# Order of the four VectorE operations between the scores and the exponentials in a local-attention step

## Chip, core and metric

The kernel is one program on one NeuronCore of a Trainium2 chip. The metric is the time of one execution on the device, in microseconds (us). TensorE (PE), VectorE (DVE), ScalarE (ACT), GpSimd (POOL) and SyncE (SP) each work through their own list of instructions in order and meet at semaphores. The order of each list is written out by hand in the kernel; there is no scheduler.

## What is computed

The input is two sequences of 1024 tokens with 128 values each. A gated linear attention layer comes first, then a feed-forward part that is itself a transformer of two layers; each layer has local attention with 8 heads of 64 values and windows of 64 tokens, and a gated GELU block. The part that the change touches is the softmax in this local attention:

```python
sim = jnp.einsum('bhwid,bhwjd->bhwij', bq, bk)          # scores: own window and the one before
i = bt[:, :, None]
j = btk[:, None, :]
mask = (i < j) | (i > j + WINDOW) | (j == -1)
sim = jnp.where(mask, -jnp.finfo(sim.dtype).max, sim)
attn = jax.nn.softmax(sim, axis=-1)                     # row maximum, subtraction, exp, division
out = jnp.einsum('bhwij,bhwjd->bhwid', attn, bv)
...
for l in range(DEPTH):                                  # DEPTH = 2
    x = _layer(x, wqkv[l], q_scale[l], k_scale[l], wo[l], ln_g[l], ln_b[l], w1[l], b1[l], w2[l], b2[l])
```

## The kernel before

The 2 x 1024 tokens are 16 tiles of 128 tokens (NT = 16), numbered so that even tiles belong to one sequence and odd tiles to the other. The program has four kinds of stretch: the recurrent stage (the gated linear attention, up to about 90 us of the trace, with the first three attention tiles worked into its end), the attention of layer 0, the gated GELU block, the attention of layer 1 and its GELU block, and the final normalisation.

Attention is a software pipeline. Step k runs a different stage of several tiles, and every engine has its own function `attn_step(k, par)` that lists what it does in the step. `staged(fn, k, par, lag, ...)` calls `fn` for tile k + lag and leaves it out where that tile does not exist. `iterate` runs the steps: k = 3 to 13 in layer 0 (`FREE_TILE` is 3; tiles 0 to 2 stand in the handwritten list of the recurrent stage) and k = 0 to 13 in layer 1, so 11 + 14 = 25 steps. Tiles 14 and 15 of each layer are in `drain`, and the tiles 0 to 2 of layer 0 in `recurrent_stage_and_first_tiles`; in both the four operations are written out separately and the change does not touch them.

In a step, the path of tile k through the engines is this:

- PE, `scores`: 4 matmuls that lay down the mask and 32 that add the products, into two PSUM banks `p_sc` (one for the even heads, called half 0, one for the odd heads, half 1). Its semaphore `sc_done` rises after the last one.
- DVE, `row_max(n, par, a)` (L2159): for half a, the negated maximum of each row, from 128x512 PSUM values to 4 columns of `neg_max`. It raises `max_ready`.
- DVE, `subtract_max(n, par, a)` (L2166): scores plus `neg_max`, from PSUM into `probs` in SBUF. It waits for `max_ready` to reach 2N + a + 1, thus for the maximum of its own half, and raises `sub_ready`.
- ACT, `exponentials(n, par, a)` (L1497): exp in place on half a of `probs`. It waits for `sub_ready` of its half, and raises `p_ready`. In ACT's list the two stand one behind the other, between the copies of `h_t` (L1462, L1463) and the copy of `qk_t` (L1489); then come the copy of `probs_t` (L1513) and the squares `sq` (L1470).
- PE, `transpose_probs` (L1051): 8 transposes of half 0 and 8 of half 1, which overwrite `p_sc`. All of it waits for both subtractions (`sub_ready` 2N + 2), and each half also for its own exponentials.
- PE then runs `project_o` of tile k - 1, `project_v` of tile k + 1, `transpose_z` of tile k - 3 (L1099), `weigh_values` of tile k, and the `scores` of tile k + 1, in this order.

DVE's list in a step is: `normalise_o` of tile k - 1 (`o_n`, L2186), the four operations on tile k, `rotate` of tile k + 2 (two products of 128x1024, L2131, waiting for PE's `project_qk`), `add_attention` (`middle`, L2193), `stats_z` and `aggregate_z` (L2200, L2206), `sum_squares` (`ss`, L2139, waiting for ACT's squares), `row_reciprocals` (L2179) and `bound_squares` (L2148). PE's `transpose_o` waits for `o_n`. POOL adds the two rotated products (L476) and scales them (L485).

Of the kernel before, what the change touches and what calls it, by code (L numbers as in the profile page):

```python
# [24 lines left out]
def build_program(nc, x, Wq, Wk, Wv, Wg, Wgk1, Wgk2, bgk2, Wo, rms_w,  # L25
# [26 lines left out]
    with ctx:  # L52
# [168 lines left out]
        def staged(fn, k, parity, lag, *args):  # L221

            n = k + lag
            if isinstance(n, int) and not 0 <= n < NT:
                return
            fn(n, (parity + lag) % 2, *args)
# [1641 lines left out]
        def _(dve):  # L1868
# [249 lines left out]
            for l in range(DEPTH):  # L2118
# [89 lines left out]
                def attn_step(k, par):  # L2208
                    staged(normalise_o, k, par, -1)
                    staged(row_max, k, par, 0, 0)  # L2210
                    staged(row_max, k, par, 0, 1)
                    staged(subtract_max, k, par, 0, 0)
                    staged(subtract_max, k, par, 0, 1)
                    staged(rotate, k, par, 2)
                    staged(add_attention, k, par, -1)
                    staged(stats_z, k, par, -2)
                    staged(aggregate_z, k, par, -2)
                    staged(sum_squares, k, par, 2)
                    staged(row_reciprocals, k, par, 0)
                    staged(bound_squares, k, par, 2)  # L2220
# [233 lines left out]
                else:  # L2454
                    recurrent_stage_and_first_tiles()
                iterate(dve, attn_step, first=0 if l else FREE_TILE, end=NT - 2)
                drain()
            feed_forward(DEPTH - 1, range(2, NG), {})
# [66 lines left out]
```

## Time and profile before

| | us |
|---|---|
| median of three runs | 422.0 |
| lowest and highest run | 421.43 and 423.57 |
| span of the profiled execution | 421.6 |
| busy in it: PE, DVE, ACT, POOL | 396.5, 336.6, 302.8, 289.7 |

The span runs from the first to the last instruction of the profiled execution and is the time that the profile shows for it; it lies 0.4 us below the median. PE's busy time is made of modelled ends of pipelined matmuls, so its 94% do not say that it never waits. In the attention stretches (from about 115 to 205 us and from 256 to 370 us) the trace repeats itself: one step takes a little over 8 us, and each engine does the same things at the same offsets in it. All of these steps together are about half of the span, so what a step waits for is the thing to read.

### The profile page before, as it was taken

To read this page: it belongs to the slowest core of one execution; us is meant where nothing else is said; L and a number is where in the kernel's file an instruction comes from. 1 tells how busy PE (TensorE), PEld (TensorE's weight loads), DVE (VectorE), ACT (ScalarE), POOL (GpSimd) and SP (SyncE) were. 2 spreads that over 40 slices of the span, in tenths; PEclk is the share of its full clock that TensorE was granted. 3 is DMA by queue.
4 is the path that set the end of the run, shared out by engine and by line. 5 is a ranking of instruction groups with operands and counts; after the bars stand their busy time and mean duration, and the time that the engine had idled before them with its cause. 6 is when DMAs were issued, how large, how long until landed. Compare 5 with 4: busy or idle time off the path is not lost. (4 is left out here: it accounts for less than half of the span.)

```text
span 421.6 us, 14510 instructions
## 1 busy us (share of the span) xinstructions
PE 396.5 (94%) x5363; PEld 269.9 (64%) x5363; DVE 336.6 (80%) x717; ACT 302.8 (72%) x658; POOL 289.7 (69%) x284
## 2 busy tenths in 40 slices
PE   4979998999999999999999999999999999999994
PEld 2656665556766767676666566666767767665563
DVE  4777887899799999899654377898999899864666
ACT  3767877778688878878864247688788878875424
POOL 2586888998888788877715346677777777761425
PEclk9998999999999999999999999999999999999999
DMA  7840000000000000000000000000000000000012
GB/s 192 306 111 3 2 5 2 3 2 2 11 12 9 15 9 8 12 13 9 8 9 14 0 2 2 9 9 8 15 9 8 15 10 8 14 6 14 7 37 64
DMA packets 21059, 10.45 MB, mean 25 GB/s; under 512 B 13252, under 2 KB 20224, under 8 KB 20992
## 3 DMA queue, kind: packets, MB, share of 16 engines
q1 hardware_dynamic: 20384, 9.32, 8.1%
q8 instruction: 45, 0.74, 0.8%
q10 hardware_dynamic: 608, 0.21, 0.2%
q14 instruction: 22, 0.18, 0.1%
HBM read 6.38 MB, written 1.05 MB: 18 GB/s over the span
## 5 line engine op out<-in xcount | busy, mean ns | idle before, releaser
L679 PE MATMUL psum<-wqkv_sb,h_t 128*128 128x512 f32 x192 | 93.4, 597 | 0.1
L476 POOL TENSOR_TENSOR qr<-rot 128x1024 f32<-128x1024 f32 x32 | 75.8, 2370 | 21.0 <-DVE rot L2131 16.7
L485 POOL TENSOR_TENSOR qr<-qr,inv 128x1024 f32<-128x1024 f32 x32 | 60.9, 1903 | 28.0 <-ACT inv L1481 28.0
L2139 DVE TENSOR_REDUCE ss<-sq 128x16 f32<-128x1024 f32 x32 | 38.9, 1216 | 14.1 <-ACT sq L1470 14.1
L2159 DVE TENSOR_REDUCE neg_max<-psum 128x4 f32<-128x512 f32 x64 | 41.2, 685 | 5.0 <-PE psum L679 4.0
L679 PE MATMUL psum<-z_t,w_sb 128*128 128x512 f32 (+1 forms) x96 | 44.7, 595 | 0.0
L1497 ACT ACTIVATE probs<-probs 128x512 f32<-128x512 f32 x62 | 38.0, 631 | 7.3 <-DVE probs L2166 6.4
L679 PEld LDWEIGHTS psum<-wqkv_sb,h_t 128*128 128x128 f32 x192 | 31.6, 191 | 17.4 <-issue 17.0
L2131 DVE TENSOR_TENSOR rot<-psum,cos_t 128x1024 f32<-128x1024 f32 x32 | 39.1, 1222 | 2.9 <-PE psum L679 1.9
L1441 ACT ACTIVATE gelu<-psum,columns 128x512 f32<-128x512 f32 (+1 forms) x24 | 16.5, 686 | 34.4 <-PE psum L679 34.4
L2166 DVE TENSOR_TENSOR probs<-psum,neg_max 128x512 f32<-128x512 f32 x62 | 39.7, 680 | 0.2
L679 PEld LDWEIGHTS psum<-v_mix,probs_t 128*64 128x64 f32 x512 | 32.2, 138 | 11.2 <-issue 11.2
L679 PE MATMUL psum<-v_mix,probs_t 128*64 128x65 f32 x512 | 36.1, 223 | 3.1 <-ACT probs_t L1513 2.8
L2131 DVE TENSOR_TENSOR rot<-psum,sin_t 128x1024 f32<-128x1024 f32 x32 | 38.8, 1213 | 0.0
L2103 DVE SCALAR_TENSOR_TENSOR hid<-psum,columns,gelu 128x512 f32<-128x512 f32 (+1 forms) x24 | 18.0, 749 | 24.3 <-ACT gelu L1441 24.3
L1470 ACT ACTIVATE sq<-psum 128x1024 f32<-128x1024 f32 x32 | 32.9, 1028 | 5.7 <-DVE rot L2131 5.7
L679 PE MATMUL psum<-v_cur,probs_t 128*64 128x65 f32 x512 | 36.7, 225 | 0.0
L679 PE MATMUL psum<-wo_sb,o_t 128*128 128x128 f32 x256 | 36.0, 283 | 0.1
L1519 ACT ACTIVATE o_t<-psum 128x512 f32<-128x512 f32 x32 | 19.1, 596 | 21.4 <-PE psum L1081 20.0
L1489 ACT ACTIVATE qk_t<-psum 128x1024 f32<-128x1024 f32 x32 | 32.8, 1024 | 2.3 <-PE psum L1003 1.7
L1513 ACT ACTIVATE probs_t<-psum 128x1024 f32<-128x1024 f32 x32 | 32.6, 1018 | 1.5 <-PE psum L1051 1.2
L679 PEld LDWEIGHTS psum<-wo_sb,o_t 128*128 128x128 f32 x256 | 31.1, 191 | 3.7 <-issue 1.0
(157 smaller groups left out, 929.0 us busy)
## 6 DMA issues: line engine op xcount, KB each, us to landing
wqkv_sb<-in_L_ffn_wqkv SPq DMA_DIRECT2D x1, 1536.0 KB, 10.0
hcat<-middle SPq DMA_DIRECT2D x32, 32.0 KB
hcat<-middle SPq DMA_DIRECT2D x32, 31.8 KB
out_x<-pong SPq DMA_DIRECT2D x7, 128.0 KB, 1.8
x_in<-in_L_attn_x SPq DMA_DIRECT2D x2, 384.0 KB, 4.6
w_sb<-in_L_ffn_w SPq DMA_DIRECT2D x1, 682.0 KB
cos_base<-rotary_cos SPq DMA_DIRECT2D x1, 512.0 KB, 5.2
sin_base<-rotary_sin SPq DMA_DIRECT2D x1, 512.0 KB, 7.0
```

The costliest lines, as they stand in the source:

```text
L476: pool.tensor_tensor(o, a, b[:, :, ::-1, :], ALU.add).then_inc(s["add_ready"], 1)
L485: pool.tensor_tensor(a, a, inv[:, :].unsqueeze(2).to_broadcast([P, 2 * AH, DH]), ALU.mult).then_inc(s["qr_ready"], 1)
L679: return pe.matmul(o, w, m, start=start, stop=stop, skip_group_check=skip)
L1470: act.activation(sq[:, :], p_qk[:, :], ACT.Square).then_inc(s["sq_ready"], 1)
L1489: act.activation(qk_t[:, at:at + 2 * INNER].rearrange("p (c w k) -> p w c k", w=2, k=W), p_turn[:, :].rearrange("p (w c k) -> p w c k", w= ...
L1497: act.activation(p, p, ACT.Exp).then_inc(s["p_ready"], 1)
L1513: act.activation(probs_t[:, :], p_sc[:, :], ACT.Copy).then_inc(s["pt_ready"], 1)
L1519: act.activation(o_t[:, :], p_vo[:, :], ACT.Copy).then_inc(s["ot_ready"], 1)
L2131: ins = dve.tensor_tensor(o[:, :].rearrange("p (i h e) -> p i h e", i=2, e=DH), x, tab.unsqueeze(2).to_broadcast([P, 2, AH, DH]), ALU.mult)
L2139: dve.tensor_reduce(ss[:, 0:4 * AH:2], sq[:, :].rearrange("p (h e) -> p h e", e=DH), AX.X, ALU.add).then_inc(s["ss_ready"], 1)
L2159: dve.tensor_reduce(neg_max[:, a * PAIRS:(a + 1) * PAIRS], heads_of(p_sc, a), AX.X, ALU.max, negate=True).then_inc(s["max_ready"], 1)
L2166: dve.tensor_tensor(heads_of(probs, a, par * AH * P), heads_of(p_sc, a), neg_max[:, a * PAIRS:(a + 1) * PAIRS].unsqueeze(2).to_broadcast([ ...
```

## The change

In `attn_step` of VectorE, and there alone, the second and the third of the four operations change places. Before, the list was maximum of half 0, maximum of half 1, subtraction of half 0, subtraction of half 1. Now the subtraction of half 0 follows directly on the maximum of half 0, and the subtraction of half 1 directly on the maximum of half 1. No operation is added or taken away, no size changes, and what each one waits for stays as written.

```diff
                 def attn_step(k, par):
                     staged(normalise_o, k, par, -1)
                     staged(row_max, k, par, 0, 0)
+                    staged(subtract_max, k, par, 0, 0)
                     staged(row_max, k, par, 0, 1)
-                    staged(subtract_max, k, par, 0, 0)
                     staged(subtract_max, k, par, 0, 1)
                     staged(rotate, k, par, 2)
                     staged(add_attention, k, par, -1)
```

This is VectorE's list around the four operations of one step of layer 0, before the change. `neg_max` is written by the maximum, `probs` by the subtraction; the semaphores that a row waits for stand in brackets, and x2 means two such rows in succession, one for each half.

```order
L2186 TENSOR_TENSOR o_n<-psum,row_rec 128x2x4x64 [waits ot_done,rec_ready]
L2159 TENSOR_REDUCE neg_max<-psum 128x4 [waits sub_ready,sc_done] x2
L2166 TENSOR_TENSOR probs<-psum,neg_max 128x512 [waits pt_done,max_ready] x2
L2131 TENSOR_TENSOR rot<-psum,cos_t 128x1024 [waits add_ready,qk_done]
L2131 TENSOR_TENSOR rot<-psum,sin_t 128x1024
```

Between a maximum and the subtraction that reads it there is always one other operation. The same place in the changed kernel:

```order
L2186 TENSOR_TENSOR o_n<-psum,row_rec 128x2x4x64 [waits ot_done,rec_ready]
L2159 TENSOR_REDUCE neg_max<-psum 128x4 [waits sub_ready,sc_done]
L2166 TENSOR_TENSOR probs<-psum,neg_max 128x512 [waits pt_done,max_ready]
L2159 TENSOR_REDUCE neg_max<-psum 128x4 [waits sub_ready,sc_done]
L2166 TENSOR_TENSOR probs<-psum,neg_max 128x512 [waits pt_done,max_ready]
L2131 TENSOR_TENSOR rot1<-psum,cos_t 128x1024 [waits add_ready,qk_done]
L2131 TENSOR_TENSOR rot2<-psum,sin_t 128x1024
```

Now each subtraction stands directly behind the maximum that it waits for. The lists of the other engines are the same as before.

## Rows read from the trace of the kernel before

**Rows 1.** The page: busy time by engine; then groups, busy us, mean ns, idle before
```profile
PE 396.5 (94%) x5363; PEld 269.9 (64%) x5363; DVE 336.6 (80%) x717; ACT 302.8 (72%) x658; POOL 289.7 (69%) x284
...
L1497 ACT ACTIVATE probs<-probs 128x512 f32<-128x512 f32 x62 | 38.0, 631 | 7.3 <-DVE probs L2166 6.4
...
L2166 DVE TENSOR_TENSOR probs<-psum,neg_max 128x512 f32<-128x512 f32 x62 | 39.7, 680 | 0.2
```
**Rows 2.** Busy time by stretch, nine steps of layer 0 (stretch: its length, busy us)
```profile
core 0: us, PE busy (x) PEld busy (x) DVE busy (x) ACT busy (x) POOL busy (x), PEclk, DMA share, GB/s
...
123.11:196.49 73.38, 73.29 (x1080) 51.10 (x1079) 67.61 (x119) 61.69 (x126) 58.90 (x48) 1.00 0.05 11
```
**Rows 3.** Timeline of VectorE, one step of layer 1 (start, duration, line, operation, idle)
```profile
296.26 0.69 DVE L2186 TENSOR_TENSOR o_n<-psum,row_rec 128x512 f32<-128x512 f32 x1
296.97 1.29 DVE L2159 TENSOR_REDUCE neg_max<-psum 128x4 f32<-128x512 f32 x2
298.17 1.28 DVE L2166 TENSOR_TENSOR probs<-psum,neg_max 128x512 f32<-128x512 f32 x2
299.42 1.22 DVE L2131 TENSOR_TENSOR rot<-psum,cos_t 128x1024 f32<-128x1024 f32 x1
...
302.02 0.28 DVE L2200 BATCH_NORM_STATS2 st_z<-hcat 128x6 f32<-128x128 f32 x1
302.34 0.18 DVE L2206 BATCH_NORM_AGGREGATE mv_z<-st_z 128x2 f32<-128x6 f32 x1
303.03 1.22 DVE L2139 TENSOR_REDUCE ss<-sq 128x16 f32<-128x1024 f32 x1 [0.51 <-ACT sq L1470]
...
305.14 1.29 DVE L2159 TENSOR_REDUCE neg_max<-psum 128x4 f32<-128x512 f32 x2
```
**Rows 4.** Timeline of VectorE, the two subtractions of that step apart
```profile
298.17 0.68 DVE L2166 TENSOR_TENSOR probs<-psum,neg_max 128x512 f32<-128x512 f32 x1
...
298.77 0.68 DVE L2166 TENSOR_TENSOR probs<-psum,neg_max 128x512 f32<-128x512 f32 x1
```
**Rows 5.** Timeline of ScalarE in the same step, the two exponentials apart
```profile
298.89 0.63 ACT L1497 ACTIVATE probs<-probs 128x512 f32<-128x512 f32 x1 [0.15 <-DVE probs L2166]
...
299.49 0.63 ACT L1497 ACTIVATE probs<-probs 128x512 f32<-128x512 f32 x1
...
300.14 1.03 ACT L1489 ACTIVATE qk_t<-psum 128x1024 f32<-128x1024 f32 x1
301.06 1.02 ACT L1513 ACTIVATE probs_t<-psum 128x1024 f32<-128x1024 f32 x1
301.97 1.03 ACT L1470 ACTIVATE sq<-psum 128x1024 f32<-128x1024 f32 x1
```
**Rows 6.** Timeline of TensorE in the same step (PEld: weight loads; PE: matmuls)
```profile
300.17 0.33 PEld L1051 LDWEIGHTS psum<-consts,probs 64*128 64x128 f32 x8
300.62 0.97 PEld L679 LDWEIGHTS psum<-wo_sb,o_t 128*128 128x128 f32 x8
...
302.33 0.14 PEld L1099 LDWEIGHTS psum<-consts,zn 128*128 128x128 f32 x1 [0.52 <-issue]
...
304.02 1.04 PE L679 MATMUL psum<-qk_t 64*64 64x128 f32 x32
```
**Rows 7.** Timeline of VectorE in both drains: last maximum, then its subtraction
```profile
211.75 0.68 DVE L2159 TENSOR_REDUCE neg_max<-psum 128x4 f32<-128x512 f32 x1
...
212.53 0.69 DVE L2166 TENSOR_TENSOR probs<-psum,neg_max 128x512 f32<-128x512 f32 x1
...
377.59 0.68 DVE L2159 TENSOR_REDUCE neg_max<-psum 128x4 f32<-128x512 f32 x1
...
378.36 0.69 DVE L2166 TENSOR_TENSOR probs<-psum,neg_max 128x512 f32<-128x512 f32 x1
```
**Rows 8.** Timeline of ScalarE and VectorE, the first two steps of layer 1
```profile
258.18 1.15 ACT L1497 ACTIVATE probs<-probs 128x512 f32<-128x512 f32 x2
...
263.85 0.69 DVE L2186 TENSOR_TENSOR o_n<-psum,row_rec 128x512 f32<-128x512 f32 x1
264.46 0.68 DVE L2159 TENSOR_REDUCE neg_max<-psum 128x4 f32<-128x512 f32 x1
```

## The prediction

> **What bounds the kernel now.** I read the page first, for how busy the engines are, then the timeline of one step, engine by engine, because the shares of busy time do not answer the question here. PE is 94% busy, DVE 80%, ACT 72% [rows 1]. From that alone DVE has a fifth of its time to spare, and some extra delay on it would seem harmless. But nine steps of layer 0 last 73.38 us, 8.15 us each, and DVE's work in them is 67.61 us [rows 2]: it idles 0.64 us a step, and the question is whether that idle time lies before the four operations or behind them. It lies behind them, before `ss`, where 0.51 us of waiting for ACT's squares are shown [rows 3].
>
> So I follow what frees each operation around the four. In the step at 297 us the last of the 32 score products ends at 304.02 + 1.04 = 305.06 [rows 6], and the next maximum starts at 305.14 [rows 3], 0.08 behind it. At the other end, the second subtraction ends at 298.77 + 0.68 = 299.45 [rows 4] and the second exponential starts at 299.49 [rows 5], 0.04 behind it. That exponential ends at 300.12, and PE loads the first weights of the second half of `transpose_probs` at 300.17 [rows 6], 0.05 behind it. From there PE works through `project_o` (from 300.62), `project_v`, `transpose_z` (302.33), `weigh_values` and the next scores, which end at 305.06 [rows 6]. This closes a **loop**: scores, two maxima, two subtractions, the second exponential, PE's second half of the transposes and everything up to the next scores. Its parts from maximum to maximum are 299.45 - 296.97 = 2.48 on DVE, 0.04, 0.63 on ACT, 0.05, then 305.06 - 300.17 = 4.89 on PE, and 0.08: together 8.17, which is the distance of the two maxima, 305.14 - 296.97 [rows 3]. Nothing is left over, so whatever is put into this loop lengthens the step by as much, unless a piece of it has slack that single rows hide.
>
> There is a second loop beside it: second exponential, `qk_t`, `probs_t`, `sq` on ACT, `ss` and `o_n` on DVE, maximum [rows 3, 5]. It holds the same four operations. In the step shown it is a little ahead: `o_n` ends at 296.26 + 0.69 = 296.95, and the maximum starts only at 296.97 [rows 3], whereas in the second step of layer 1 the maximum starts 0.08 before the end of `o_n` (264.46 against 263.85 + 0.69 = 264.54) [rows 8], as two DVE operations do that do not wait for each other. So it has some 0.1 us of slack to the first loop in the usual step, and sets the pace itself in a few steps at the start of layer 1.
>
> **What the change does, part by part.** Number and size of the operations stay. DVE's 0.68 us for each of the four stays too.
>
> *The first subtraction comes earlier.* It ends 1.88 us behind the first maximum now (298.17 + 0.68 - 296.97) [rows 3, 4]. It will end at about 0.78 + 0.68 = 1.46, worked out below: 0.42 earlier. What waits for it is the first exponential, where ACT shows an idle time of 0.15 us [rows 5]. That is all that ACT can win there, since before it ACT is at the copies of `h_t`. It buys nothing behind it, as the second exponential is freed by the second subtraction and not by the first exponential: two exponentials in which the second is not held start 1.15 - 0.63 = 0.52 us apart [rows 8], and here they start 0.60 apart [rows 5]. The transposes of half 0 wait for both subtractions in any case. I cost this part at nothing.
>
> *Each subtraction now waits for the operation directly before it.* Independent neighbours on DVE overlap at their ends: the two maxima last 1.29 together at 0.68 each, and the first subtraction starts 1.20 behind the first maximum, so 0.60 from start to start [rows 3]. The trace of before has two places where a subtraction follows directly on the maximum that it waits for, in the drains: 211.75 to 212.53 is 0.78, and 377.59 to 378.36 is 0.77 [rows 7]. That is 0.18 more than 0.60, and the maximum's end is 0.10 away where otherwise there is an overlap of 0.08. It is the same pair of operations with the same sizes, so it is the value that I take. The nearest other row bounds it from below: `st_z` to `mv_z`, where the second reads what the first wrote, takes 0.32 from start to start for an operation of 0.28 [rows 3]; with the same overlap of 0.08 it would be 0.20, so 0.12 more. I keep 0.12 to 0.19 for the range.
>
> *The sum for one step.* Maximum at 0, subtraction at 0.78, second maximum at 0.78 + 0.60 = 1.38 (it waits for the scores and for the subtractions of the tile before, both done), second subtraction at 1.38 + 0.78 = 2.16, end at 2.84. Before it was 2.48. So the second exponential and the second half of the transposes come 2 x 0.18 = **0.36 us later** in each step.
>
> *Over 25 steps.* In layer 0, all 11 steps at 0.36 give 3.96. In layer 1, the first step has late exponentials for another reason (ACT's pair is at 258.18, only 0.52 apart [rows 8]); I estimate about 0.1. In the next three, the loop over ACT sets the pace. There the copy `qk_t` also waits for PE's transposes of `qr`, which takes some of the delay; I take 0.3 each, 0.9. The other 10 give 3.6. The sum is 3.96 + 0.1 + 0.9 + 3.6 = **8.6 us**. The drains and the first three tiles of layer 0 keep their order and cost nothing, and the delay is handed on at the end of each layer, as the blocks behind it wait for the same scores and transposes.
>
> *What else moves.* Behind the second subtraction stand `rotate` (it starts at 299.42 now [rows 3], about 0.3 later then), `middle` and the statistics of z. The 0.51 us of waiting before `ss` is the cover for them, and `ss` itself moves by what ACT's chain moves. PE has no work that it could bring forward into the gap before the second half of the transposes, because its list is in order. No DMA and no queue is passed.
>
> Against the span of 421.6 this gives 430.2, and against the median of 422.0, which lies 0.4 above the span, **430.6 us**.
>
> *A rule against this.* The rows show that a subtraction directly behind its maximum starts 0.18 later than an independent neighbour [rows 7]. The Trainium skill (VectorE: DVE Perf Modes, The DRAIN you can't avoid) says of chained VectorE operations that "the semaphore costs nothing extra here", as each operation waits for the pipeline to empty anyway. By that rule the added time would be nothing and the kernel would stay at 422.0. The trace disagrees at both places that it has.
>
> **The rivals.**
>
> *Nothing changes (422.0).* A dependent neighbour costs no more than an independent one, and what the drains show comes from something else in a drain. Then the second subtraction ends at 2.48 as before. For it: there are only two such pairs, and both are in drains. Against it: in both the same 0.10 gap stands, the scores of the tile are long done when its second maximum has run, and the pair `st_z` and `mv_z` shows a like cost in the steady steps [rows 3]. The same time would come out if the delay were real but met slack between 300.17 and 305.06 on PE: a weight load with 0.52 us of idle time before it stands there [rows 6]. Against that, it is PE's own sequence, while the matmuls of `project_v` still run.
>
> *Slower by less (427.5).* The steady pair costs only 0.12, as the lower row has it: 0.24 a step, and 21 full steps and about 0.5 for the other four give 5.5. Or some 0.1 of slack in a step swallows part of 0.36, with nearly the same result.
>
> *Faster (418.8).* The first exponential gets free 0.42 earlier, and ACT's 0.15 us of idle time before it goes away. If the ACT list, and not the second subtraction, decides when the second exponential starts, the loop gets shorter by up to 0.15 in 21 steps, 3.2 us. It decides from the point where a maximum and its subtraction follow each other at 0.52 or less, so that the second subtraction would end before ACT is through with the first half. The rows have 0.78, and the second exponential starts 0.04 behind the second subtraction in the rows, so I hold this very unlikely.
>
> *The change doesn't do what it says.* VectorE's list shows the four operations exchanged in the steady steps and nothing else, so this one is left out.
>
> **How the numbers follow.** Full cost, 430.6: 0.80. Slower by less, about 427.5: 0.10. Nothing: 0.06. Faster: 0.04. The range takes in the first two. Its lower end is 0.12 per pair with a little slack (0.2 a step, 25 steps, 5.0, so 427.0, and 0.4 less for a run nearer the lowest), 426.6. Its upper end is 0.19 per pair and no discount in layer 1 (25 x 0.38 = 9.5) above a run that lies 1 us over the median, 432.5. A measurement of this kernel can tell about 0.5%, 2.1 us, from no change. Slower by more than that has 0.90, within it 0.06, faster 0.04.
>
> **What would show it.** In the profile of the changed kernel: each subtraction starts about 0.78 behind its maximum; the second subtraction ends 2.84 behind the first maximum; the first exponential starts right behind `h_t` and the second one 0.04 behind the second subtraction, with about 0.5 us of ACT idle between them; PE's second half of the transposes starts 0.05 behind the exponential; the maxima of two steady steps lie 8.5 us apart instead of 8.15. DVE's and ACT's busy time stay. The prediction is wrong if the pairs follow at 0.60, or if they follow at 0.78 and the step is still 8.15: then a piece of the loop had slack, and the idle time of PE behind the transposes shows where.

## Result, and the profile after

The changed kernel takes 427.58 us (median of four runs, 427.36 to 427.76), beside 421.89 for the kernel before in the same comparison: ratio 1.0127, 95% interval 1.0101 to 1.0153. That is 5.7 us slower, where 8.6 were forecast. Beside the variants of the next section it was run once more on another occasion: 427.49 against 421.54, ratio 1.0139 (1.0125 to 1.0153).

The span of the profiled execution is 425.5 us, 3.9 more than before. The attention itself accounts for more than that: the run of after reached its first steady step 1.81 us earlier (113.20 against 115.01), by an offset that lies ahead of everything that the change touches. The profiled execution of the kernel before was the longest of its four, 423.57 us, and its span lies some 1.9 below its own time, as that of the kernel after does (425.5 and 427.36). That it lies only 0.4 below the median comes from this. Some 0.7 us of the offset is there by 28 us (the same operation of GpSimd, L407, starts at 28.35 and at 27.67); between there and 35 us it grows to 1.9 (L444, 35.08 and 33.22). In that stretch the granted clock of TensorE, in the column before the last two, was lower before than after:

```profile
31.00:33.00 2.00, 2.00 (x10) 2.00 (x11) 0.69 (x1) 1.94 (x7) 1.90 (x3) 0.50 0.04 8
```

```profile
31.00:33.00 2.00, 2.00 (x13) 0.76 (x13) 2.00 (x5) 1.94 (x8) 1.22 (x2) 1.00 0.00 0
```

The first row is the kernel before, at the lower of the clock's two levels, 1.2 GHz; the second is the kernel after, at the upper one, 2.4 GHz. From 27 to 31 us TensorE had been busy for 2.53 us in the first and for 2.60 in the second, and both kernels have the same instructions there, so what made the clock fall is not shown. To leave this offset out I measure from the first maximum of the steady steps of a layer to the first maximum of its drain. In the timeline of VectorE of the kernel before:

```profile
115.01 0.69 DVE L2159 TENSOR_REDUCE neg_max<-psum 128x4 f32<-128x512 f32 x1
...
204.68 0.69 DVE L2159 TENSOR_REDUCE neg_max<-psum 128x4 f32<-128x512 f32 x1
...
256.09 0.69 DVE L2159 TENSOR_REDUCE neg_max<-psum 128x4 f32<-128x512 f32 x1
...
370.51 0.69 DVE L2159 TENSOR_REDUCE neg_max<-psum 128x4 f32<-128x512 f32 x1 [0.25 <-PE psum L679]
```

and of the kernel after:

```profile
113.20 0.69 DVE L2159 TENSOR_REDUCE neg_max<-psum 128x4 f32<-128x512 f32 x1
...
205.70 0.69 DVE L2159 TENSOR_REDUCE neg_max<-psum 128x4 f32<-128x512 f32 x1 [0.16 <-PE psum L679]
...
257.12 0.69 DVE L2159 TENSOR_REDUCE neg_max<-psum 128x4 f32<-128x512 f32 x1
...
374.40 0.69 DVE L2159 TENSOR_REDUCE neg_max<-psum 128x4 f32<-128x512 f32 x1 [0.16 <-PE psum L679]
```

Layer 0, 11 steps: 89.67 before, 92.50 after, 2.83 more. Layer 1, 14 steps: 114.42 and 117.28, 2.86 more. Together 5.69, the whole difference of the medians; the stretch between the layers is the same (51.41 and 51.42).

The step that answers to [rows 3, 4], VectorE in the kernel after:

```profile
298.14 0.69 DVE L2186 TENSOR_TENSOR o_n<-psum,row_rec 128x512 f32<-128x512 f32 x1
298.85 0.69 DVE L2159 TENSOR_REDUCE neg_max<-psum 128x4 f32<-128x512 f32 x1
299.57 0.69 DVE L2166 TENSOR_TENSOR probs<-psum,neg_max 128x512 f32<-128x512 f32 x1
300.18 0.68 DVE L2159 TENSOR_REDUCE neg_max<-psum 128x4 f32<-128x512 f32 x1
300.89 0.69 DVE L2166 TENSOR_TENSOR probs<-psum,neg_max 128x512 f32<-128x512 f32 x1
...
305.16 1.22 DVE L2139 TENSOR_REDUCE ss<-sq 128x16 f32<-128x1024 f32 x1 [0.54 <-ACT sq L1470]
...
307.24 0.69 DVE L2159 TENSOR_REDUCE neg_max<-psum 128x4 f32<-128x512 f32 x1
```

From maximum to subtraction it is 0.72 and 0.71 here (0.72 to 0.73 in most steps), from subtraction to the next maximum 0.61. The second subtraction ends at 300.89 + 0.69 - 298.85 = 2.73 behind the first maximum, where it was 2.48. The next first maximum is 8.39 away.

VectorE still waits for ACT's squares ahead of `ss`, 0.54 us where it was 0.51, so its idle time lies behind the four operations as before.

ScalarE in the same step, beside [rows 5]:

```profile
300.64 0.63 ACT L1497 ACTIVATE probs<-probs 128x512 f32<-128x512 f32 x1
301.62 0.63 ACT L1497 ACTIVATE probs<-probs 128x512 f32<-128x512 f32 x1 [0.35 <-DVE probs L2166]
```

The first exponential starts at 1.79 (it was 1.92), the second one at 2.77 (2.52), 0.04 behind the end of its subtraction. Between them ACT now stands still for 0.35.

TensorE beside [rows 6], first its weight loads, then the last of the scores:

```profile
302.30 0.33 PEld L1051 LDWEIGHTS psum<-consts,probs 64*128 64x128 f32 x8 [0.29 <-ACT probs L1497]
```

```profile
306.12 1.04 PE L679 MATMUL psum<-qk_t 64*64 64x128 f32 x32
```

The second half of the transposes starts at 3.45, 0.05 behind the end of the exponential (before: 3.20), and the trace now names the exponential as what the load waited for. From there to the end of the scores it is 4.86 (before 4.89), then 0.08 to the next maximum. Every link of the loop but the one on VectorE has kept its length within 0.03.

By stretch, nine steps of layer 0, beside [rows 2]:

```profile
121.56:197.31 75.75, 74.18 (x1080) 51.12 (x1079) 68.99 (x119) 61.97 (x126) 58.93 (x48) 1.00 0.05 11
```

75.75 instead of 73.38 is 2.37 for nine steps, 0.26 each, with the same number of instructions on every engine. The granted clock of TensorE is 1.00 in both, the upper of its two levels (2.4 GHz), so it is no part of this. The groups of the page, beside [rows 1]:

```profile
L1497 ACT ACTIVATE probs<-probs 128x512 f32<-128x512 f32 x62 | 38.9, 630 | 12.7 <-DVE probs L2166 11.8
...
L2166 DVE TENSOR_TENSOR probs<-psum,neg_max 128x512 f32<-128x512 f32 x62 | 42.3, 689 | 1.9
```

The idle time ahead of the exponentials went from 7.3 to 12.7. The one before the subtractions is only 1.9, which is the 50 gaps of 0.03 to 0.04. The rest of what VectorE lost doesn't show as idle at all: it is overlap that is gone. It shows as busy time instead, since time in which two operations overlap is counted once: with the same 119 operations VectorE is busy for 68.99 us in these nine steps, where it was 67.61.

### The profile page after: what moved, and what is told of

It reads as the page before. It is cut to its first block and busy times, and to the rows that moved or that the text cites. A ratio compares the mean times of both kernels' runs of the same rounds, so it can differ in the third digit from the quotient of the medians.

```text
span 425.5 us, 14510 instructions
## 1 busy us (share of the span) xinstructions
PE 396.8 (93%) x5363; PEld 267.9 (63%) x5363; DVE 340.4 (80%) x717; ACT 303.2 (71%) x658; POOL 289.7 (68%) x284
## 5 line engine op out<-in xcount | busy, mean ns | idle before, releaser
L1497 ACT ACTIVATE probs<-probs 128x512 f32<-128x512 f32 x62 | 38.9, 630 | 12.7 <-DVE probs L2166 11.8
L2159 DVE TENSOR_REDUCE neg_max<-psum 128x4 f32<-128x512 f32 x64 | 43.3, 685 | 4.8 <-PE psum L679 4.0
L2166 DVE TENSOR_TENSOR probs<-psum,neg_max 128x512 f32<-128x512 f32 x62 | 42.3, 689 | 1.9
L679 PE MATMUL psum<-qk_t 64*64 64x128 f32 x1024 | 33.5, 269 | 0.0
```

Source lines behind the costliest of these rows:

```text
L679: return pe.matmul(o, w, m, start=start, stop=stop, skip_group_check=skip)
L1497: act.activation(p, p, ACT.Exp).then_inc(s["p_ready"], 1)
L2159: dve.tensor_reduce(neg_max[:, a * PAIRS:(a + 1) * PAIRS], heads_of(p_sc, a), AX.X, ALU.max, negate=True).then_inc(s["max_ready"], 1)
L2166: dve.tensor_tensor(heads_of(probs, a, par * AH * P), heads_of(p_sc, a), neg_max[:, a * PAIRS:(a + 1) * PAIRS].unsqueeze(2).to_broadcast([ ...
```

## Experiments

Each is compared with the kernel before, run on the same chip at the same time.

**Take the dependency away and keep the alternation.** The kernel leaves out the row's own maximum as the shift of the softmax. `neg_max` gets two slots by parity, and the subtractions of the steady steps read the maxima of the previous tile. The order is the changed one; the last argument makes `subtract_max` read the other slot.

```diff
-                    staged(subtract_max, k, par, 0, 0)
+                    staged(subtract_max, k, par, 0, 0, 1, True)
                     staged(row_max, k, par, 0, 1)
-                    staged(subtract_max, k, par, 0, 1)
+                    staged(subtract_max, k, par, 0, 1, 1, True)
```

> The changed order (maximum, subtraction, maximum, subtraction), but in the 25 steady steps each subtraction reads the row maxima of the tile before (neg_max has two slots), so it waits for nothing that has just run. The shift of the softmax is thus another one than the row's own maximum; sizes and counts of operations stay. Theory (the added time is the wait of each subtraction for the maximum directly before it, inside a loop without slack): neighbours start 0.60 us apart again, the second subtraction ends 2.48 behind the first maximum, the step is 8.15, and the time is that of the kernel before, 421.9, within 1. Rival (the alternation of the two kinds of operation costs by itself, as each switches what is read and written): the pairs stay at 0.72 to 0.73, the step at 8.39, the time at 427.6.

Measured: 421.55 against 421.56, ratio 0.9992 (0.9973 to 1.0011). VectorE in one step of layer 1:

```profile
303.28 0.69 DVE L2159 TENSOR_REDUCE neg_max<-psum 128x4 f32<-128x512 f32 x1
303.89 0.68 DVE L2167 TENSOR_TENSOR probs<-psum,neg_max 128x512 f32<-128x512 f32 x1
304.49 0.68 DVE L2159 TENSOR_REDUCE neg_max<-psum 128x4 f32<-128x512 f32 x1
305.09 0.68 DVE L2167 TENSOR_TENSOR probs<-psum,neg_max 128x512 f32<-128x512 f32 x1
```

The four stand in the changed order and start 0.60 to 0.61 apart, as in the kernel before. The alternation costs nothing; all of the loss comes from each subtraction depending on the maximum directly ahead of it. The run takes away two things at once, the wait at the semaphore and the read of what has just been written, so it does not show which of the two costs the time.

**One pair instead of two.** Only the second subtraction reads the maxima of the previous tile (the second of the two edits above).

> As the run before, but only the second subtraction reads the maxima of the tile before; the first one still waits for the maximum directly before it. Theory: one pair of 0.12 to 0.13 us a step instead of two, 25 steps, 2.8 to 3.1 above the kernel before, so 424.9, step 8.27. Rival (only the second pair matters, since it alone frees the second exponential): 421.9. Rival of the alternation: 427.6.

Measured: 424.74 against 421.56, ratio 1.0067 (1.0045 to 1.0088), 3.2 us.

```profile
305.21 0.69 DVE L2159 TENSOR_REDUCE neg_max<-psum 128x4 f32<-128x512 f32 x1
305.93 0.69 DVE L2167 TENSOR_TENSOR probs<-psum,neg_max 128x512 f32<-128x512 f32 x1
306.54 0.68 DVE L2159 TENSOR_REDUCE neg_max<-psum 128x4 f32<-128x512 f32 x1
307.14 0.68 DVE L2167 TENSOR_TENSOR probs<-psum,neg_max 128x512 f32<-128x512 f32 x1
```

One distance of 0.72, the other of 0.60, and about half of the loss. So each pair costs about the same, and the two add up, as far as one run with one pair can show. The first pair counts in full, although the first subtraction itself ends earlier than in the kernel before: what it costs is handed on to the second one behind it.

**Something short in between.** A memset of one column stands between each maximum and its subtraction, in the changed order.

```diff
                     staged(row_max, k, par, 0, 0)
+                    staged(short, k, par, 0, 0)      # dve.memset(spare[:, a:a + 1], 0.0)
                     staged(subtract_max, k, par, 0, 0)
                     staged(row_max, k, par, 0, 1)
+                    staged(short, k, par, 0, 1)
                     staged(subtract_max, k, par, 0, 1)
```

> The changed order with a VectorE memset of one column per partition between each maximum and its subtraction, 50 in all. Theory (the subtraction starts 0.04 behind the end of its maximum, and what VectorE does meanwhile is free): the memset starts before the maximum has ended, the subtraction stays at 0.73, time 427.6, within 0.6. Rival (a dependent subtraction pays a fixed price on top of what stands before it): the memset adds its own 0.06 to 0.10 twice a step, 3 to 5 us, 430.6 to 432.6. Rival (any operation in between hides the wait wholly, as the second maximum did): 421.9 plus the memsets, 424 to 427.

Measured: 427.83 against 421.56, ratio 1.0129 (1.0098 to 1.0160).

```profile
307.79 0.69 DVE L2160 TENSOR_REDUCE neg_max<-psum 128x4 f32<-128x512 f32 x1
308.43 0.06 DVE L2210 MEMSET spare<- 128x1 f32 x1
308.51 0.69 DVE L2167 TENSOR_TENSOR probs<-psum,neg_max 128x512 f32<-128x512 f32 x1
```

The memset runs at the end of the maximum, and the subtraction still starts 0.72 behind the maximum, 0.03 behind its end. So the price is no fixed fee of a dependent operation. It is the time until the result of the operation ahead is there, and 50 more instructions in that time are free. What hid it in the kernel before was an operation long enough to fill it.

**The same swap in a drain.** Tile 14 of each layer gets the changed order too.

```diff
                     row_max(k, 0, 0)
+                    subtract_max(k, 0, 0)
                     row_max(k, 0, 1)
-                    subtract_max(k, 0, 0)
                     subtract_max(k, 0, 1)
```

> The changed order also for tile 14 of each layer, in the drain, so 27 places instead of 25; tile 15 stays. Theory: tile 14 is in the same loop, 2 x 0.25 = 0.5 more than the changed kernel, 428.1. Of the distance from maximum to subtraction, which is 0.78 for tile 15 and 0.72 to 0.73 in the steps: if the drain as a place makes the 0.78, tile 14 has it as well; if it is what ScalarE does in tile 15 (it reads the scores and neg_max itself there), tile 14 has 0.73.

Measured: 427.95 against 421.56, ratio 1.0135 (1.0104 to 1.0166). It is some 0.4 above the changed kernel, which agrees with the 0.5 expected, but the intervals overlap, so the time alone does not show it.

```profile
205.94 0.69 DVE L2159 TENSOR_REDUCE neg_max<-psum 128x4 f32<-128x512 f32 x1 [0.16 <-PE psum L679]
206.67 0.69 DVE L2166 TENSOR_TENSOR probs<-psum,neg_max 128x512 f32<-128x512 f32 x1
207.28 0.68 DVE L2159 TENSOR_REDUCE neg_max<-psum 128x4 f32<-128x512 f32 x1
207.99 0.69 DVE L2166 TENSOR_TENSOR probs<-psum,neg_max 128x512 f32<-128x512 f32 x1
```

In the drain the distance is 0.73 and 0.71, as in the steps. So it isn't the place in the program that makes the 0.78 of tile 15 [rows 7].

**Is it ScalarE, which reads `neg_max` and the scores of tile 15 meanwhile?** In the kernel before, ScalarE waits with that until the subtraction is done.

```diff
+                    act.wait_ge(s["sub_ready"], 2 * (base + last) + 2)
                     exponentials_of_scores(last, 1)
```

> The kernel before, in which in the drain ScalarE's exponentials of tile 15 (which read the scores and neg_max) wait until VectorE's subtraction of tile 15 is done. If ScalarE's reading at the same time makes the distance of 0.78 from maximum to subtraction in the drains, it falls to 0.72 or 0.73 here, as in the steps of the changed kernel; if two maxima ahead of the subtraction make it, it stays 0.77 to 0.78. The time rises by up to 1 us in each drain, 422.5 to 424.

Measured: 423.33 against 421.52, ratio 1.0046 (1.0033 to 1.0059). VectorE in the second drain:

```profile
376.31 0.68 DVE L2160 TENSOR_REDUCE neg_max<-psum 128x4 f32<-128x512 f32 x1
377.08 0.69 DVE L2167 TENSOR_TENSOR probs<-psum,neg_max 128x512 f32<-128x512 f32 x1
```

Still 0.77, with ScalarE idle until 377.81. That suspicion falls.

**Is the earlier first exponential worth anything?** In the changed kernel ScalarE copies `h_t` in the idle time ahead of `o_t`, and so is free for the first exponential sooner.

```diff
-                    staged(copy_o_t, k, par, -1)
                     if k + 3 > 1:
                         staged(copy_h_t, k, par, 3)
+                    staged(copy_o_t, k, par, -1)
                     staged(exponentials, k, par, 0, 0)
```

> The changed kernel, with ScalarE's copies of h_t of tile k + 3 ahead of its copy of o_t in each step, where ScalarE shows 0.77 us of idle time, so that ScalarE is free for the first exponential at about 1.33 behind the first maximum instead of 1.77. Theory (the second subtraction alone frees the second exponential, and the first exponential is off the loop): the first exponential starts some 0.3 earlier, the second one stays at 2.77, the step at 8.40, the time at 427.6, within 0.6. Rival (the earlier first subtraction is worth something once ScalarE is free for it): the step gets shorter by 0.1 or more, 425 or less.

Measured: 428.12 against 421.52, ratio 1.0162 (1.0145 to 1.0179). Half of a microsecond more than the changed kernel, which lies at the edge of what I expected; the intervals overlap, so it is no gain and not clearly a loss. ScalarE in the step whose first maximum is at 306.72:

```profile
308.17 0.63 ACT L1497 ACTIVATE probs<-probs 128x512 f32<-128x512 f32 x1
309.49 0.63 ACT L1497 ACTIVATE probs<-probs 128x512 f32<-128x512 f32 x1 [0.69 <-DVE probs L2166]
```

The first exponential starts at 1.45 now, 0.34 sooner, the second one at 2.77 as before. What is won at the first is waited away before the second, 0.69 instead of 0.35.

**Shorten VectorE's link instead.** From the kernel before: ScalarE computes the exponentials of half 0 straight from the scores, with the negated maximum as bias, as the drain does for tile 15. VectorE has one subtraction less.

```diff
-                    staged(exponentials, k, par, 0, 0)
+                    staged(exponentials_of_scores, k, par, 0)
                     staged(exponentials, k, par, 0, 1)
...
                     staged(row_max, k, par, 0, 1)
-                    staged(subtract_max, k, par, 0, 0)
-                    staged(subtract_max, k, par, 0, 1)
+                    staged(subtract_max, k, par, 0, 1, 2)
```

> From the kernel before: half 0 has no subtraction on VectorE any more; ScalarE computes its exponentials straight from the scores, with the negated maximum as bias, in four operations of one head each (as the drain does for tile 15). The second subtraction ends at about 2.06 behind the first maximum instead of 2.48. ScalarE is at the copies of h_t until 1.77 and then needs 4 x 0.257 before the second exponential, so that starts at 2.80 instead of 2.52. Theory (what counts is when the second exponential ends): 0.28 a step longer, up to 7 us, 426 to 428.6, though VectorE has 0.6 less to do in a step. Rival (VectorE's part of the loop decides): 0.4 a step shorter, 412.

Measured: 426.01 against 421.52, ratio 1.0108 (1.0095 to 1.0121). With the same edit, and the copies of `h_t` ahead of that of `o_t` as in the run above:

> As the run before, and ScalarE's copies of h_t ahead of its copy of o_t. ScalarE can then start on the scores at about 1.23, and the second exponential at 1.23 + 4 x 0.257 = 2.26, where it was 2.52 in the kernel before. From there PE's own work is next: its transposes of qr end at 3.05 and the copy qk_t cannot start before 3.09 (was 3.17), and the second half of the transposes not before about 3.02 (was 3.20). Theory: 0.1 to 0.18 a step shorter than the kernel before, 25 steps, 417.5 to 419.5. Rival (the copies of h_t were needed earlier, or ScalarE becomes the bound, with 0.5 us more to do in a step): no gain or a loss, 421 to 424.

Measured: 419.78 against 421.52, ratio 0.9964 (0.9951 to 0.9977). Both runs leave out one thing: half 0 of tile 0 of layer 1 goes into the exponential without its subtraction, since ScalarE has that tile in a list of its own, which these edits do not touch. The run after them edits it too. The two together show the mechanism from the other side. VectorE's last subtraction ends 2.07 behind the first maximum in both, 0.41 earlier than before. Alone, that makes the kernel slower, as the second exponential then comes later: in the run without the moved copies it starts at 308.51, 2.73 behind the maximum at 305.78. With ScalarE free in time it starts at 2.28, and the kernel is faster.

**The kernels that may be better than both.**

```diff
                     copy_h_t(3, 1)
-                    exponentials(0, 0, 0)
+                    exponentials_of_scores(0, 0)
                     exponentials(0, 0, 1)
```

> The run act_half once more, with one omission mended: ScalarE writes out tile 0 of layer 1 ahead of its steps, and in the two earlier runs half 0 of that tile went into the exponential without its subtraction. Here all tiles get it, so nothing is left out. One tile's timing changes; the theory expects the time of act_half, 419.8, within 0.6, and a step of 8.0 to 8.2 in which PE's two halves of the transposes follow each other without a gap.

Measured: 419.81 against 421.54, ratio 0.9963 (0.9948 to 0.9978). ScalarE and TensorE's weight loads in the step whose first maximum is at 294.12:

```profile
295.42 1.13 ACT L1506 ACTIVATE probs<-psum,neg_max 128x128 f32<-128x128 f32 x4
296.41 0.66 ACT L1497 ACTIVATE probs<-probs 128x512 f32<-128x512 f32 x1
297.25 1.02 ACT L1489 ACTIVATE qk_t<-psum 128x1024 f32<-128x1024 f32 x1 [0.18 <-PE psum L1003]
```

```profile
296.49 0.58 PEld L1003 LDWEIGHTS psum<-consts,qr 64*128 64x128 f32 x16 [0.76 <-POOL qr L485]
296.99 0.58 PEld L1051 LDWEIGHTS psum<-consts,probs 64*128 64x128 f32 x16
```

The second exponential ends at 2.95, PE loads the 16 transposes of the probabilities without a break, and `qk_t` waits for PE instead. So the second exponential no longer sets the step. Of the 0.20 by which it ends earlier only 0.06 arrive in the step, since the next thing was near:

```profile
286.06:342.75 56.69, 56.62 (x841) 39.39 (x841) 48.80 (x85) 51.16 (x119) 44.16 (x35) 1.00 0.05 11
```

Seven steps in 56.69, 8.10 each, beside 57.11 and 8.16 in the kernel before (296.97 to 354.08). VectorE is busy for 48.80 in them instead of 52.54, and that drop of 3.74 shortens the seven steps by only 0.42.

Two candidates for that next thing are both without slack in this trace. One is PE's own list. The other is the second loop of the prediction, over ACT's copies, `ss` and `o_n`: `o_n` ends at 294.13, and PE loads its transposes 0.05 behind it,

```profile
294.18 0.42 PEld L1081 LDWEIGHTS psum<-consts,o_n 128*128 128x128 f32 x4
```

as it does in the kernel before (`o_n` ends at 296.95, its transposes load at 297.00). Which of the two sets the 8.10 is not shown. The moved copies of `h_t` alone, in the order of the kernel before, were not run either, so their share in the gain is open; in the changed order they brought none.

The other way keeps every operation's kind and cuts it differently: 3, 3 and 2 heads.

```diff
-                    staged(subtract_max, k, par, 0, 0)
-                    staged(subtract_max, k, par, 0, 1)
+                    staged(subtract_heads, k, par, 0, 0, 3, "sub_ready")
+                    staged(subtract_heads, k, par, 0, 3, 6, "mid_sub")
+                    staged(subtract_heads, k, par, 0, 6, 8, "sub_ready")
...
-                    staged(exponentials, k, par, 0, 0)
-                    staged(exponentials, k, par, 0, 1)
+                    staged(exponentials_of_heads, k, par, 0, 0, 3)
+                    staged(exponentials_of_heads, k, par, 0, 3, 6)
+                    staged(exponentials_of_heads, k, par, 0, 6, 8)
```

> From the kernel before, with all arithmetic kept: in the steady steps the two maxima stay as they are, and the subtraction and the exponential are cut into three pieces of 3, 3 and 2 heads instead of two of 4. No subtraction stands directly behind a maximum that it alone waits for except the first, which waits for the first maximum only. VectorE needs some 0.07 more, so the last subtraction ends at about 2.55 behind the first maximum instead of 2.48; but the last exponential has 256 columns instead of 512 and lasts about 0.41 instead of 0.63. Theory (what counts is when the last exponential ends): it ends at 3.0 to 3.07 instead of 3.15, the step is 0.08 to 0.1 shorter, 25 steps, 419 to 420. Rival (VectorE's time in the loop counts): 0.07 a step longer, 423.2. Rival (PE has its own work until then): no change.

Measured: 420.46 against 421.54, ratio 0.9982 (0.9973 to 0.9992): faster, by about half of what I expected. VectorE and ScalarE in one step:

```profile
295.27 1.29 DVE L2172 TENSOR_REDUCE neg_max<-psum 128x4 f32<-128x512 f32 x2
296.47 1.35 DVE L2189 TENSOR_TENSOR probs<-psum,neg_max 128x384 f32<-128x384 f32 x3
```

```profile
297.06 1.30 ACT L1506 ACTIVATE probs<-probs 128x384 f32<-128x384 f32 x3
```

The last subtraction ends at 2.55, and yet the last exponential ends at 3.09 instead of 3.15: the shorter last piece does what was expected. That is 0.06, not 0.08 to 0.15, as ScalarE is still at the second piece when the third one is ready.

The changed kernel stood beside these two:

> The changed kernel as it is, once more, beside the two variants below on one chip: 427.6, within 0.5, ratio to the kernel before 1.012 to 1.015. In its trace the step is 8.39 to 8.44, as in the first one.

Measured: 427.49, as given above; in its trace the step is the same as in the first one.

**What is left of the 0.05.** Where a subtraction follows on two maxima in succession it starts 0.77 to 0.78 behind the second one; where the maximum ahead of it itself followed on something else, 0.71 to 0.73. A last run puts a memset of one column into two places of the variant with ScalarE's half: between the maxima in layer 0, ahead of the subtraction in layer 1.

```diff
                     staged(row_max, k, par, 0, 0)
+                    if l == 0:
+                        dve.memset(spare[:, 0:1], 0.0)
                     staged(row_max, k, par, 0, 1)
+                    if l == 1:
+                        dve.memset(spare[:, 1:2], 0.0)
                     staged(subtract_max, k, par, 0, 1, 2)
```

> act_half_all, in which a subtraction follows on two maxima in succession and starts 0.77 to 0.78 behind the second one (0.72 to 0.73 where one maximum stands ahead). In the steps of layer 0 a memset of one column stands between the two maxima, in the steps of layer 1 between the second maximum and the subtraction. If it is the succession of two maxima without anything between them that makes the 0.05 more, the distance falls to 0.72 or 0.73 in layer 0; if it is what directly precedes the subtraction, it changes in layer 1. Both are off PE's path here, so the time stays at 419.8, within 1.

Measured: 420.11 against 421.51, ratio 0.9968 (0.9952 to 0.9984). One step of layer 0:

```profile
152.65 0.69 DVE L2160 TENSOR_REDUCE neg_max<-psum 128x4 f32<-128x512 f32 x1
...
153.27 0.69 DVE L2160 TENSOR_REDUCE neg_max<-psum 128x4 f32<-128x512 f32 x1
...
153.29 0.06 DVE L2213 MEMSET spare<- 128x1 f32 x1
154.04 0.69 DVE L2167 TENSOR_TENSOR probs<-psum,neg_max 128x512 f32<-128x512 f32 x1
```

and one of layer 1:

```profile
318.08 1.29 DVE L2160 TENSOR_REDUCE neg_max<-psum 128x4 f32<-128x512 f32 x2
319.32 0.06 DVE L2216 MEMSET spare<- 128x1 f32 x1
319.45 0.69 DVE L2167 TENSOR_TENSOR probs<-psum,neg_max 128x512 f32<-128x512 f32 x1
```

In layer 0 it is 0.77, although the memset stands between the two maxima in VectorE's list (the profile puts its start 0.02 behind that of the second maximum, which itself starts 0.62 behind the first). In layer 1 the subtraction starts 0.08 behind the end of the two maxima (318.08 + 1.29 = 319.37), as without the memset. Both of my suppositions fall: neither the absence of anything between the two maxima nor what stands directly ahead of the subtraction makes the difference. What makes it stays open.

## Why the prediction came out as it did

*The loop.* Right. The trace of after has its links again, 0.04, 0.63, 0.05, 4.86 and 0.08, all but one as before and that one 0.03 shorter, and only VectorE's link is longer, 2.73 for 2.48. The steady steps are longer by about that, 0.26 in layer 0 and 0.23 in the last ten of layer 1. The two runs with ScalarE's half show the same from the other side.

*The earlier first subtraction.* Predicted at nothing; its exponential came 0.13 earlier, and moving it another 0.34 earlier brought nothing. Right.

*The price of a pair.* This is the term that was mis-sized. I took 0.18, from the subtraction behind the maximum in the two drains [rows 7], with the words "it is the same pair of operations with the same sizes, so it is the value that I take". In the steps it is 0.11 to 0.13. What distinguishes the drain's pair, as far as the runs show, is that two maxima stand ahead of it without a subtraction between (why that matters stays open), and I had read the row as if only the two operations counted. My lower row, `st_z` to `mv_z`, had 0.12 [rows 3], and it was the better one: the same kind of gap, 0.04 behind the end, in the steady step itself. Per step this makes 0.25 instead of 0.36. Three of the signs named for the changed profile are off by this one term: the second subtraction ends at 2.73 and not 2.84, ACT idles 0.35 between the exponentials and not 0.5, the maxima lie 8.39 apart and not 8.5. A fourth, that DVE's busy time stays, missed for its own reason: overlap that is lost counts as busy time (68.99 for 67.61 in nine steps).

*The count.* 21 full steps at 0.36 and 1.0 for the other four were predicted. In layer 0 the 11 steps gave 2.83, 0.26 each. In layer 1 the first step gave nothing, where I had 0.1; the exponentials are late there for their own reasons, and the slack swallowed all. The next three gave about 0.6 together, where I had 0.9, and the last ten 2.27. With the right price of a pair my list of steps would have given 21 x 0.25 = 5.25 and, with the other four scaled alike (1.0 x 0.25 / 0.36), 0.7 more: 5.9, for 5.7 measured.

*The total.* 430.6 was forecast for the case that I gave a chance of 0.80. What came, 427.6, is the time of the case "slower by less", 427.5, to which I gave 0.10, and by its mechanism, a pair of 0.12. The sign and the range, 426.6 to 432.5, held, the range because its lower end was built on that smaller pair. The step from span to median, 0.4, did no harm, as 430.6 is also 422.0 + 8.6, but it was read from an untypical execution.

*The rivals.* "Nothing changes" is refuted by the first run, which takes the dependency alone away and has the whole loss back, 421.55. "Faster" is refuted by the result itself, and the run with the moved copies shows that a still earlier first exponential brings nothing.

*The rule on chained operations.* The Trainium skill (VectorE: DVE Perf Modes, The DRAIN you can't avoid) has the semaphore cost nothing extra. Here the two subtractions with a wait on their neighbour start 0.71 to 0.73 behind it, and without that wait, in the same order, 0.60 to 0.61. The measurement decides, and it was 5.7 us in this kernel.

## What to carry to other kernels

Before two independent chains on one engine are rewritten as one after the other, look at what stands between a producer and its consumer: interleaving (maximum, maximum, subtraction, subtraction) hides the wait for the result, and finishing one chain first exposes it, here 0.12 us for each pair. A result that comes earlier is worth something only if its consumer releases the next link; ask which of two results is waited for last, and shorten the last piece rather than the sum. And where a duration between two operations is taken from another place in the program, compare what stands ahead of both, not only the two.

## What I had not expected of the hardware

- The overlap that VectorE lost hardly shows as its idle time: the page has 1.9 us of it ahead of 62 subtractions, while each of 50 pairs cost 0.12, 6 us in all. The start-to-start distance shows it (0.60 against 0.72), and so does the busy time (68.99 against 67.61 us in nine steps, with the same operations); the idle column doesn't.
- A memset of one column between a maximum and its subtraction costs nothing (427.83 beside 427.58 and 427.49 without it).
- A subtraction behind two maxima starts 0.77 to 0.78 behind the second one, with or without ScalarE reading the same data (0.77 in both), with or without a memset between the maxima, while behind an alternated maximum it is 0.71 to 0.73, in a step and in a drain alike.
- ScalarE with more work can help: in the variant with its half and its copies moved ahead it is busy for 51.16 of 56.69 us, where the kernel before has 47.99 of 57.11, and the kernel is 0.4% faster.
